# Spreading table fills and moving weight preparation in a gated cross-attention block

**Trace summary.** How to read it: one execution, slowest core, us unless ns; L and a number is a source line. 1 busy time by engine, 2 the same in 40 slices (tenths; PEclk the granted TensorE clock), 3 DMA queues, 4 the chain that set the end, 5 groups by cost and what they waited for, 6 DMA issues and landing times.

```text
span 237.9 us, 7879 instructions
## 1 busy us (share of the span) xinstructions
PE 209.5 (88%) x2984; PEld 141.4 (59%) x2984; DVE 183.7 (77%) x499; ACT 115.8 (49%) x208; POOL 129.2 (54%) x204
## 2 busy tenths in 40 slices
PE   0247999779888989989989989989899999999995
PEld 0124555456565656666666657656657766787664
DVE  5449478988798998998897887888688787768742
ACT  2360745635466568466567466433531443324430
POOL 6781677734799699785785675685451101111000
PEclk9999999979999999999999999999999999999999
DMA  3764954633003532453002002000000111001111
GB/s 92 196 116 121 233 124 107 138 91 108 24 3 73 140 83 64 107 115 78 15 3 58 23 3 69 14 3 0 3 3 0 45 44 44 25 22 44 44 44 44
DMA packets 25010, 15.24 MB, mean 64 GB/s; under 512 B 2755, under 2 KB 23410, under 8 KB 24978
## 3 DMA queue, kind: packets, MB, share of 16 engines
q1 hardware_dynamic: 23746, 14.40, 24.4%
q10 hardware_dynamic: 720, 0.25, 0.4%
q0 software_dynamic: 512, 0.15, 0.4%
HBM read 9.54 MB, written 2.10 MB: 49 GB/s over the span
## 4 chain that ended last, share of the span: by engine, by line
PE 75%; DVE 7%; issue 6%; DMA 6%; POOL 4%; SPq 1%; ACT 0%; POOLq 0%; DVEq 0%
PE pAV L1106 11%; PE pAV L1024 10%; PE pS L986 10%; PE pAV L1032 8%; PE pST L1002 7%; PE pS L1098 6%; PE pST L1098 5%; DMA X<-in_x_dram 4%; PE pST L997 3%; PE pT L1053 3%; PE pST L1011 3%; DVE rden L752 2%; DMA u_n<-in_L_ffn_u_dram 2%; PE pS L1085 1%; PE pT L934 1%
## 5 line engine op out<-in xcount | busy, mean ns | idle before, releaser
L728 DVE TENSOR_REDUCE nmax<-pS 128x4 bf16<-128x312 f32 x128 | 60.0, 477 | 19.5 <-PE pS L986 10.3
L413 POOL TENSOR_TENSOR PT<-PT 104x256 f32<-104x256 f32 x64 | 46.8, 730 | 46.4 <-ACT PT L547 46.2
L547 ACT ACTIVATE PT<-pST 104x768 f32<-104x768 f32 x64 | 48.3, 807 | 31.4 <-PE pST L1011 31.4
L986 PE MATMUL pS<-KM,QM 128*128 128x312 bf16 x112 | 34.2, 305 | 5.6 <-DVE nmax L728 5.2
L752 DVE RECIPROCAL rden<-pAV 128x128 f32<-128x128 f32 x32 | 30.6, 957 | 3.7 <-PE pAV L1032 1.7
L426 POOL TENSOR_TENSOR vx<-CV,headv 104x384 f32<-104x384 f32 x32 | 32.6, 1019 | 0.0
L1106 PE MATMUL pAV<-w2T,r 128*128 128x128 f32 x240 | 28.3, 275 | 0.0
L1002 PE MATMUL pST<-QT,KX 32*104 32x128 f32 x768 | 28.2, 281 | 0.0
L1106 PEld LDWEIGHTS pAV<-w2T,r 128*128 128x128 f32 x240 | 27.6, 192 | 0.7 <-issue 0.7
L1024 PE MATMUL pAV<-PT,vx 104*32 104x128 f32 x768 | 27.6, 277 | 0.0
L1002 PEld LDWEIGHTS pST<-QT,KX 32*104 32x104 f32 x768 | 26.8, 177 | 0.1
(11 more groups left out here) (136 smaller groups left out, 308.4 us busy)
## 6 DMA issues: line engine op xcount, KB each, us to landing
CV<-in_ctx_dram SPq DMA_DIRECT2D x24, 104.0 KB
KM<-KXb SPq DMA_DIRECT2D x28, 78.0 KB, 2.1
out_dram<-X SPq DMA_DIRECT2D x7, 256.0 KB, 2.3
CV<-in_ctx_dram SPq DMA_DIRECT2D x12, 100.0 KB
QM<-QTb SPq DMA_DIRECT2D x28, 32.0 KB, 1.9
CV<-in_ctx_dram SPq DMA_DIRECT2D x16, 52.0 KB
X<-in_x_dram SPq DMA_DIRECT2D x1, 768.0 KB, 10.4
C<-in_ctx_dram SPq DMA_DIRECT2D x1, 616.0 KB
```

What stands on the lines that cost most here:

```text
L413: nc.gpsimd.tensor_tensor(PT2[b % 2][:, pair], PT[b % 2][:, pair, 0], PT[b % 2][:, pair, 1], ALU.add).then_inc(s_PT2, 1)
L547: nc.scalar.activation(PT[b % 2][:, pair].rearrange("r g j q -> r g (j q)"), st[0:JR, pair, 0:NJ * SQ], ACT.Exp, scale=float(D) ** -0.5).t ...
L728: nc.vector.tensor_reduce(nmax[:, g, 0:GH], pS[g % 2][:, 0:GK].rearrange("p (j v k) -> p v j k", j=NJ, k=KJ), AX.XY, ALU.max, negate=True) ...
L986: nc.tensor.matmul(pS[g % 2][:, 0:GK], QM[p][g][:, t], KM[p][g][:, t], start=True, stop=True).then_inc(s_S, 1)
```

**Starting point.**

| what | value |
|---|---|
| time, median of three runs (lowest, highest) | 240.34 us (239.49, 247.08) |
| time of the profiled execution | 239.66 us |
| its span on the core | 237.9 us |
| TensorE matmul busy | 209.5 us, 88% |
| VectorE busy | 183.7 us, 77% |
| ScalarE busy | 115.8 us, 49% |
| GpSimd busy | 129.2 us, 54% |
| chain that ended last: TensorE, VectorE, issue, DMA, GpSimd | 75%, 7%, 6%, 6%, 4% |

**Task.**

```python
# x: 32 x 128 x 128, ctx: 32 x 77 x 128, mask: 1 x 1 x 128 x 77, 16 heads of 8
q = layernorm(x)
energy = einsum('nqhd,nkhd->nhqk', heads(q), heads(ctx))
energy = where(mask == 0, -1e20, energy)
attn = softmax(energy / sqrt(128), axis=3)
x = x + tanh(g_xattn) * (einsum('nhql,nlhd->nqhd', attn, heads(ctx)) @ w_out.T + b_out)

def bitlinear(x, w):                       # w_fc: 512 x 128, w_proj: 128 x 512
    scale = clip(mean(abs(w), axis=1, keepdims=True), 1e-5)
    tern = clip(round(w / scale), -1, 1)
    return x @ ((w + (tern - w)) * scale).T

y = layernorm(x)
h = bitlinear(y, w_fc) + gate * (y @ v.T @ fast_b.T @ u.T)
r = maximum(h, 0)
out = x + tanh(g_ffn) * bitlinear(r * r, w_proj)
```

**Patch.** The copies into the tables `KM` and `QM`, which stood ahead of step 0 (keys, buffer 1) and in steps 0 to 4, now stand in steps 0 to 6. The fourth load of `X` is new: batches 4 to 7 have one of their own, and the last, of batches 16 to 31, stands behind the own rows of keys and queries of group 1. The first keys, and the statistics of batches 0 to 3, are made ahead of the mask's strips and of the mask itself; the first scores wait for a quarter of the rounded keys; the first transposed queries go to a bank of `pST`. Scales and comparisons stand in steps 19 to 22 in place of 5 to 10, the sums on GpSimd in 21 to 25 in place of 8 to 12, and the transposes in 26 and 30 in place of 14 and 18; the two comparisons are joined by one `scalar_tensor_tensor`. Small loads (pads, `w_out`, `fast_b`, `v`, `headv`) are issued by GpSimd in another order, and `u` after step 4.

```diff
@@ -32,7 +32,7 @@
               ((2 * KJ, MAX_ROW - 2 * KJ, 0), (MAX_ROW + GD, PAD_ROW + 1 - MAX_ROW - GD, MAX_ROW - 2 * KJ)))
 KEY_THIRD_LOADS = 16 * 8
 
-X_ENDS, C_ENDS, CV_ENDS = (4, 16, 32), (4, 8, 16, 32), (4, 8, 16, 24, 32)
+X_ENDS, C_ENDS, CV_ENDS = (4, 8, 16, 32), (4, 8, 16, 32), (4, 8, 16, 24, 32)
 
 
 
@@ -45,7 +45,11 @@
 
 
 STRIP_THIRDS = ((0, 0, 1, 2), (0, 1, 2, 2))
-SMALL_STEPS = (2, 3, 6, 7)
+SMALL_STEPS = (2, 18, 19, 22)
+
+SCALES_FC, COMPARE_FC, SCALES_PROJ, COMPARE_PROJ = 19, 20, 21, 22
+THROUGH_FC, SCALE_FC, TURN_FC = (21, 22), 23, 26
+THROUGH_PROJ, SCALE_PROJ, TURN_PROJ = (24, 25), 26, 30
 EXP_LATE, VALUES_LATE, PROJECT_LATE = 1, 2, 3
 LAST_STEP = B - 1 + PROJECT_LATE
 
@@ -300,9 +305,17 @@
                 group = batches(C_ENDS, n)
                 sp.dma_start(C[0:SK, group], cr[:, group]).then_inc(s_load_c[n], 16)
 
-            def load_pads(n):
-                group = slice(TG, B) if n else slice(0, TG)
-                sp.dma_start(C[SK:SKP, group], cr[0:1, group]).then_inc(s_pad_c[n], 16)
+            def load_key_thirds():
+                sp.wait_ge(s_cleared, 1)
+                keys = c_keys.bitcast(bf16)
+                for strip, thirds in enumerate(zip(*STRIP_THIRDS)):
+                    at = strip * STRIP
+                    for third in sorted(set(thirds)):
+                        same = [n for n in range(2) if thirds[n] == third]
+                        for row, size, skip in THIRD_ROWS[third]:
+                            sp.dma_start(key_thirds[at + skip:at + skip + size, same[0]:same[-1] + 1],
+                                         keys[row:row + size].unsqueeze(1).broadcast_to([size, len(same), GK])
+                                         ).then_inc(s_key_thirds, 16)
 
             def load_pairs(n):
 
@@ -330,36 +343,24 @@
 
             load_x(0)
             load_c(0)
-            load_pads(0)
             load_x(1)
             load_c(1)
-            load_pads(1)
-            sp.wait_ge(s_cleared, 1)
-            keys = c_keys.bitcast(bf16)
-            for strip, thirds in enumerate(zip(*STRIP_THIRDS)):
-                at = strip * STRIP
-                for third in sorted(set(thirds)):
-                    same = [n for n in range(2) if thirds[n] == third]
-                    for row, size, skip in THIRD_ROWS[third]:
-                        sp.dma_start(key_thirds[at + skip:at + skip + size, same[0]:same[-1] + 1],
-                                     keys[row:row + size].unsqueeze(1).broadcast_to([size, len(same), GK])
-                                     ).then_inc(s_key_thirds, 16)
+            load_x(2)
+            load_key_thirds()
             load_pairs(0)
-            for place in range(1, GH + 1):
-                sp.dma_start(CV[place * KJ - 1:place * KJ, :, NJ - 1], cr[0:1]).then_inc(s_pads, 16)
             load_c(2)
-            load_x(2)
-            sp.dma_start(wfc_n[:], w_fc.rearrange("(t p) d -> p t d", p=128)).then_inc(s_w_fc, 16)
             load_pairs(1)
             own_keys(1)
             own_queries(1)
-            sp.dma_start(wpr_n[:], w_proj).then_inc(s_w_proj, 16)
+            load_x(3)
             load_pairs(2)
             own_keys(2)
             own_queries(2)
             load_c(3)
+            sp.dma_start(wfc_n[:], w_fc.rearrange("(t p) d -> p t d", p=128)).then_inc(s_w_fc, 16)
             own_keys(3)
             own_queries(3)
+            sp.dma_start(wpr_n[:], w_proj).then_inc(s_w_proj, 16)
             load_pairs(3)
             own_keys(4)
             own_queries(4)
@@ -379,11 +380,18 @@
         @block.gpsimd
         def _(pool):
 
+            cr = ctx_in.rearrange("b k d -> k b d")
+            sel = c_sel.bitcast(bf16)
+
+            def load_sel(g):
+                at = g * STRIP
+                pool.dma_start(selmask[at:at + KJ], sel[0:KJ, 0:JR]).then_inc(s_sel, 16)
+                pool.dma_start(selmax[at:at + GH], sel[MAX_ROW:MAX_ROW + GH, 0:JR]).then_inc(s_sel, 16)
+
+            pool.dma_start(C[SK:SKP, 0:TG], cr[0:1, 0:TG]).then_inc(s_pad_c[0], 16)
             for n, g in enumerate((g_xattn, g_ffn, gate)):
                 pool.dma_start(gains[:, n:n + 1], g.partition_broadcast(128)).then_inc(s_gains, 16)
-            pool.dma_start(wo_n[:], w_out).then_inc(s_w_out, 16)
-            pool.dma_start(fb_n[:], fast_b).then_inc(s_fast, 16)
-            pool.dma_start(v_n[:], v).then_inc(s_fast, 16)
+            pool.dma_start(C[SK:SKP, TG:B], cr[0:1, TG:B]).then_inc(s_pad_c[1], 16)
             nc.gpsimd.memset(minus_half[:], -0.5)
             nc.gpsimd.memset(eps[:], EPS).then_inc(s_filled, 1)
             pool.wait_ge(s_filled, 1)
@@ -436,31 +444,23 @@
                 if deviations_of(i) is not None:
                     deviations(deviations_of(i))
 
-            links = [0]
-
-            def link(ins):
-
-                links[0] += 1
-                ins.then_inc(s_pool_chain, 1)
-                pool.wait_ge(s_pool_chain, links[0])
-
             t_fc, d_fc, t_proj, d_proj = tern[:, HID:], tern_d[:, HID:], tern[:, 0:HID], tern_d[:, 0:HID]
             w_fc_n, w_proj_n = wfc_n[:].rearrange("p t d -> p (t d)"), wpr_n[:]
 
-            def round_fc():
+            def less_fc():
                 pool.wait_ge(s_compared, 1)
-                link(nc.gpsimd.tensor_tensor(t_fc, t_fc, d_fc, ALU.subtract))
+                nc.gpsimd.tensor_tensor(d_fc, t_fc, w_fc_n, ALU.subtract).then_inc(s_less, 1)
 
             def through_fc():
-                link(nc.gpsimd.tensor_tensor(d_fc, t_fc, w_fc_n, ALU.subtract))
+                pool.wait_ge(s_less, 1)
                 nc.gpsimd.tensor_tensor(t_fc, w_fc_n, d_fc, ALU.add).then_inc(s_rounded, 1)
 
-            def round_proj():
+            def less_proj():
                 pool.wait_ge(s_compared, 2)
-                link(nc.gpsimd.tensor_tensor(t_proj, t_proj, d_proj, ALU.subtract))
+                nc.gpsimd.tensor_tensor(d_proj, t_proj, w_proj_n, ALU.subtract).then_inc(s_less, 1)
 
             def through_proj():
-                link(nc.gpsimd.tensor_tensor(d_proj, t_proj, w_proj_n, ALU.subtract))
+                pool.wait_ge(s_less, 2)
                 nc.gpsimd.tensor_tensor(t_proj, w_proj_n, d_proj, ALU.add).then_inc(s_rounded, 1)
 
             def group_deviation(n):
@@ -468,30 +468,33 @@
                 wait(pool, s_xn, n)
                 nc.gpsimd.tensor_tensor(frstd[:], fveps[:], minus_half[:], ALU.pow).then_inc(s_frstd, 1)
 
+            pool.wait_ge(s_cleared, 1)
+            load_sel(0)
             deviations(0)
+            for g in range(1, GROUPS):
+                load_sel(g)
+            deviations(1)
             pool.dma_start(headv[:], c_headv).then_inc(s_headv, 16)
-            pool.wait_ge(s_cleared, 1)
-            sel = c_sel.bitcast(bf16)
-            for g in range(GROUPS):
-                at = g * STRIP
-                pool.dma_start(selmask[at:at + KJ], sel[0:KJ, 0:JR]).then_inc(s_sel, 16)
-                pool.dma_start(selmax[at:at + GH], sel[MAX_ROW:MAX_ROW + GH, 0:JR]).then_inc(s_sel, 16)
-            deviations(1)
+            for place in range(1, GH + 1):
+                pool.dma_start(CV[place * KJ - 1:place * KJ, :, NJ - 1], cr[0:1]).then_inc(s_pads, 16)
+            pool.dma_start(wo_n[:], w_out).then_inc(s_w_out, 16)
+            pool.dma_start(fb_n[:], fast_b).then_inc(s_fast, 16)
+            pool.dma_start(v_n[:], v).then_inc(s_fast, 16)
             pool.wait_ge(s_small, 1)
             for b in range(TG):
                 pool.wait_ge(s_qn, b + 1)
                 nc.gpsimd.tensor_tensor(X[:, b], X[:, b], bias[:], ALU.add).then_inc(s_xb, 1)
             for i in range(LAST_STEP + 1):
                 step(i)
-                if i == 1:
+                if i == 4:
                     pool.dma_start(u_n[:], u.rearrange("(t p) n -> p t n", p=128)).then_inc(s_fast, 16)
-                if i == 8:
-                    round_fc()
-                if i == 9:
+                if i == THROUGH_FC[0]:
+                    less_fc()
+                if i == THROUGH_FC[1]:
                     through_fc()
-                if i == 11:
-                    round_proj()
-                if i == 12:
+                if i == THROUGH_PROJ[0]:
+                    less_proj()
+                if i == THROUGH_PROJ[1]:
                     through_proj()
                 if i == B - 3:
                     group_deviation(0)
@@ -512,18 +515,19 @@
             act.dma_start(bias[:], b_out.partition_broadcast(128)).then_inc(s_bias, 16)
             act.wait_ge(s_maskT, 1)
             nc.scalar.activation(maskq[:], pMaskT, ACT.Copy).then_inc(s_maskT_ev, 1)
-            act.wait_ge(s_gains, 48)
-            nc.scalar.activation(tanhs[:], gains[:, 0:2], ACT.Tanh).then_inc(s_tanh, 1)
-
-            def transposed_queries(n):
+
+            def transposed_queries(n, bank=pT[:]):
 
                 act.wait_ge(s_TQ, n + 1)
                 wait(act, s_own_q, 16 * GROUPS * (n - 2))
```

(103 more changed lines are left out.)

**Effect.** New time over old: 1.011, so slower.

The changed kernel takes 242.99 us (median of 4 runs, 241.80 to 243.46) against 240.44 us: the ratio is 1.011, with a 95% interval of 1.0073 to 1.0147. It is slower by about 1%. A ratio compares only those executions of the two kernels that lie within 1.5% of the fastest of their kernel, and a median is that of all of them. The profiled execution took 243.46 us with a span of 241.4 us, 3.5 us more than before.

The account below looks back on a forecast made before the run. No single engine was taken to bound the first seven steps: TensorE and VectorE wait for each other through two score banks. Minus 4.5, minus 4.5, plus 2, plus 2 and perhaps minus 1 gave 234.5 us, range 230.0 to 239.0.

Parts of the forecast that it names:

- The start: Before step 0: copies behind the maxima, first keys and second X load earlier put first maxima at about 14.5 us: minus 4.5.
- The warm-up moves with the start: At the kernel's start: a part of TensorE's warm-up moves with the earlier start, which may add minus 1 us.
- The last load of X: Step 4: the 1 MB load, issued near 31 us, lands near 38 but is wanted at about 35; charged 2 us.
- Steps 4 to 7: VectorE's extra work holds the maxima there; spread or moved to steps 19 to 22, it stops most of this: minus 4.5 us.
- The moved work costs back 2 us in steps 19 to 22: Later stretch: VectorE has 0.67 us of slack in a step, so the moved work costs back some 2 us.
- The length of the comparisons: In steps 4 to 7 before the change, the eight comparisons on VectorE were read as 0.3 us each.
- The slower rival: Step 4: X's late load holds VectorE and TensorE 8 us, later steps give back 4: 244 us; chance of slower 0.06.

**Why the prediction was wrong.**

**The main cause of the slower time is the weight preparation that was moved to a later place: it was forecast to cost 2 us and cost 9.2, of which 4.8 came from one placement, the first comparisons on VectorE right behind the keys' expansion.** With these comparisons, and the scales and comparisons of `w_proj` behind them, one step later and nothing else changed the kernel took 238.6 us in place of 243.0. The early steps gained 6.1 us, 8 by the forecast. How much of the earlier start is kept hangs on the moment at which TensorE's clock rises, and on the last load of X (1 MB, batches 16 to 31), which takes the gain back where the clock rises early. With this load alone issued earlier the median was 238.3 us, and the faster executions took 236.0 to 237.0. With the load earlier, the comparisons later and two pieces of VectorE's work swapped in step 1 (the copies into `KM` ahead of the scaling of `w_out`), two of four executions took 234.3 and 234.7 us, the others 238.3 and 238.7.

*The start: minus 4.5 us.* Right in its mechanism, too small. With the copies behind the maxima, and keys and statistics ahead, the first maximum came at 11.6 us in place of 19.0 and the start of step 1 at 15.3 in place of 21.9. No run parts these changes from each other.

*The warm-up moves with the start: perhaps minus 1 us.* This step failed, and it had no figure behind it. Before, TensorE's matmuls reached full speed near 29.9 us; in the traced execution of the changed kernel they reached it for a few microseconds near 23 us, fell back at 26, and were at half to 43 us. TensorE had begun earlier, but it did not become fast earlier for good: steps 1 to 4 took 29.5 us where they had taken 22.1, and 6.6 us of head start were gone at step 5. The moment differs from one execution to the next. With X's last load issued earlier, one execution of the kernel reached full clock near 24.5 us and another near 43: steps 2 to 4 took 16.0 us in the one and 22.6 in the other, and the steps around them the same to 0.3 us. The Trainium skill, "TensorE: Matmul & The Clock Gate", Part 1, says that the monitor behind the gate runs free of the kernel's start, so that the same kernel becomes fast at different moments. That these traces differ agrees with it, but the section puts the variation at half a microsecond either way, and here it is some 18 us, so this rule alone does not account for it.

*The last load of X: plus 2 us.* The wait was foreseen at the right place (issue near 31 us forecast, 33.1 to 34.5 measured; wanted at about 35), but its size depends on the clock, and the forecast had tied neither to the other. In three traces in which full clock came near 25 us, VectorE waited 3.4, 4.0 and 4.35 us for the load in step 4, TensorE stood, its clock fell to half, and step 5 took 7.0 to 7.4 us in place of 5.2. Where TensorE is at half clock to 43 us, as in the changed kernel's own trace, the steps come too late to meet the wait. One loss stands in for the other: step 6 started at 50.0 us in the changed kernel's trace, at 48.5 with the swap in step 1 and at 49.4 with 13 matmuls on zeros put ahead of step 0, the last two at full clock from 25 us on, and the whole times were 243.0, 242.3 and 242.9 us. With the load issued at 22 us and an early clock, step 6 started at 43.3 us.

*Steps 4 to 7: minus 4.5 us.* Right in the mechanism, and somewhat too large in sum: the four steps took 20.2 us in place of 23.6, 3.4 less. Steps 5 to 7 took 13.8 in place of 19.2, while step 4, at half clock for most of its length, took 2.0 us more. Before, the queries' copies stood right behind the keys' expansion, and TensorE waited 2.04 us for a maximum and was at half clock from about 50.3 to 53.7 us (timelines of VectorE and TensorE, before):

```profile
44.89 1.45 DVE L704 TENSOR_TENSOR KX<-pT,headk 128x1248 f32<-128x1248 f32 x1
46.26 2.24 DVE L720 COPY QM<-mask_thirds 128x512 bf16<-128x512 bf16 x4
...
48.94 0.31 PE L986 MATMUL pS<-KM,QM 128*128 128x312 bf16 x1 [2.04 <-DVE nmax L728]
```

*The moved work costs back 2 us in steps 19 to 22.* The largest miss: steps 19 to 23 took 30.5 us in place of 21.3. Slack was counted as an average of 0.67 us in a step. But the maxima that free TensorE's score banks stand in one row with VectorE's other work, and the first comparisons came right behind the keys' expansion of 1.45 us, a pile like the one that the change takes apart in step 5. VectorE was away from the maxima for 5.2 us, TensorE stood for 3.65 and ran at half clock for some 6 us behind it. Moved by one step, the same work took 4.8 us less over steps 19 to 24, and its longest wait of 1.16 us left the clock at full. The remaining 4.4 us of the 9.2 came with the moved work even so. Among it are small products of the low-rank branch on TensorE, which the diff moves from steps 3, 6 and 7 to 18, 19 and 22 and which the forecast did not count; what each of them costs is not shown.

*The length of the comparisons* was read as 0.3 us each, from eight in a row of which most ran beside an idle GpSimd. Behind the keys' expansion GpSimd's sums ran beside them and they took 3.8 us in all; one step later, with GpSimd waiting, 2.0. The Trainium skill, "SBUF — State Buffer", section "Who interferes with whom", says that VectorE and GpSimd share one port pair of SBUF: a fast (2-port) form of VectorE and a GpSimd instruction exclude each other, and the one that issues first holds the pair for its whole instruction. The trace agrees: the first four comparisons took 2.11 us with GpSimd busy beside them and 0.86 with it idle.

*The slower rival: 244 us, by a stop of 8 us in step 4.* The measured time lies near this number by luck. Step 4 took 6.4 us in the trace, and what made the kernel slower than before stood in steps 19 to 23.

What stays open is what decides, from one execution to the next, when the clock rises. The gap of 1.43 us in step 2 is not needed for a late rise: with the comparisons one step later and the early steps unchanged TensorE had no such gap and was at half clock to 43 us all the same. The matmuls on zeros ahead of step 0 gave full speed in one trace, but it was gone at 11.75 us. Nor do the two losses explain all of the spread: the kernel with the comparisons one step later took 235.5 to 240.3 us in ten executions, of which one is traced.

**What to carry to other kernels.**

Where an engine frees another's buffers, side work in it is to be judged by the longest unbroken piece and not by the average slack: here 2.0 us in one piece made TensorE wait 1.16 us and left its clock at full, while 3.6 us made it wait 2.04, 5.2 us made it wait 3.65, and both of these were followed by half clock. So work is better kept out of a step with a periodic extra. A head start is worth only what the loads can follow: for each load, compare the issue behind its new neighbours in the queue with the earliest moment of its use, not the present one. When a mended stall moves the time by nothing, look one or two steps on for the stall that took its place. And where two executions of one kernel differ by 3%, one trace of each variant does not show what the variant did.

**What the hardware showed that was not expected.**

- TensorE ran at half clock for 28 us though it was busy in nearly all of it: with the comparisons one step later alone, the 24 matmuls of a step took 1.49 us in steps 1 to 4 (15.9 to 38.7 us) and 0.82 later.
- The column of the granted clock said 1.00 for all of that stretch. The two window lines below, of that kernel, are at half and at full speed by their matmuls; in the changed kernel's own trace the same stretch is told as 0.50. The length of a repeated matmul is the better witness.

```profile
30.00:32.00 2.00, 2.00 (x30) 1.59 (x29) 1.49 (x6) 0.80 (x4) 0.00 (x0) 1.00 0.00 0
...
50.00:52.00 2.00, 2.00 (x38) 1.37 (x37) 1.97 (x6) 1.67 (x4) 0.04 (x1) 1.00 0.01 5
```

- Thirteen matmuls on zeros ahead of step 0 left step 1 at half clock (6.21 us), the same as without. With X's last load issued earlier besides, a score matmul took 0.32 us at 11.34 us and 0.44 at 11.75: the clock had risen with them and fell again before step 1.
